# Reordering the opening of a four-layer graph kernel: chunked adjacency, weights from a second queue, table load moved

### Which function is being tuned?

```python
# x (16,512,128), adj (16,512,512), all float32
def L0(x, adj, eps, W1, b1, W2, b2):              # W1 128x256, W2 256x128
    h = (1.0 + eps) * x + einsum('bnm,bmd->bnd', adj, x)
    return relu(h @ W1 + b1) @ W2 + b2

def L1(x, adj, ...):
    h = relu(bn1(conv1(x)))                       # 1x1 convolution
    h = bn2(conv2(h))                             # 17 taps along the nodes, 128 -> 128
    x_conv = relu(h + x)
    s = x @ w_se.T + b_se
    A = exp(-squared_distance(s)) * adj
    x_nmp = A @ relu(x @ w_msg.T + b_msg)
    return gru(concat(x_conv, x_nmp), x)          # w_ih 384x256, w_hh 384x128

x = layernorm(x + L0(x, adj, ...))
x = layernorm(x + L1(x, adj, ...))
x = layernorm(x + L2(x, adj, ...))                # attention with batch norms over the batch
x = layernorm(x + L3(x, adj, ...))                # attention with row-normalised weights
```

### Which lines change?

The adjacency of element 0 comes in four transfers of 128 rows, each with a semaphore of its own, and `aggregate(0)` waits for each as it gets to it. x in feature-major form (`xT`) is issued behind them, with its own semaphore. `w1`, `cols` and `scal` are issued by ScalarE on its own queue instead of by SyncE, with the semaphore `s_first`; ScalarE then runs a one-element Relu on a constant before it waits. VectorE splits `w1` and makes `h0` before it computes the batch-norm constants. TensorE does the three small constant products after `hid(0)` and no longer ahead of it. The low part of the 17-tap weights is made after `finish_x1(0)`, and both parts of `w_ih` within iteration 0, behind the distance rows; TensorE has waits of its own for them. The second adjacency is issued without the wait for the first.

```diff
@@ -279,12 +279,15 @@
         SE = slice(64, P)
 
         s_w = sem("s_w")
+        s_first = sem("s_first")
+        s_chunk = [sem(f"s_chunk{c}") for c in range(C)]
         s_adj = sem("s_adj")
         s_adj2 = sem("s_adj2")
         s_w2 = sem("s_w2")
         s_w3 = sem("s_w3")
         s_split = sem("s_split")
         s_x = sem("s_x")
+        s_xf = sem("s_xf")
         s_pre = sem("s_pre")
         s_prep = sem("s_prep")
         s_half = sem("s_half")
@@ -349,7 +352,7 @@
         PA = [yk[:].rearrange("p c d -> p (c d)"), x2k[:].rearrange("p c d -> p (c d)"), x1T[:, 0, :], x1T[:, 1, :]]
 
         block = ctx.enter_context(nc.Block())
-        N_WLOAD = 13
+        N_WLOAD = 10
         PRE_STEPS = 6 + 3 + RSQRT_STEPS + 4
         GATES = 4
         S_STEPS = 7
@@ -499,17 +502,17 @@
 
             def load_x(b):
                 sp.dma_start(xk[:], x_tok[b].rearrange("(c p) d -> p c d", p=P)).then_inc(s_x, 16)
-                sp.dma_start(xT[:], x_fm[b]).then_inc(s_x, 16)
-
-            load_x(0)
-            load_adj(0)
-
-
-            for dst, src in ((col[:], cols), (sc[:, :], scal.rearrange("(a r) -> a r", a=1).broadcast_to((P, 2))),
-                             (raw(0, 2 * D), w1), (l2w[:], l2_w), (l3w[:], l3_w), (ident[:], ident_in),
+                sp.dma_start(xT[:], x_fm[b]).then_inc(s_xf, 16)
+
+            sp.dma_start(xk[:], x_tok[0].rearrange("(c p) d -> p c d", p=P)).then_inc(s_x, 16)
+            for c in range(C):
+                sp.dma_start(adj[:, adj_slot(0), c, :], adj_t[0, c * P:(c + 1) * P, :]).then_inc(s_chunk[c], 16)
+            sp.dma_start(xT[:], x_fm[0]).then_inc(s_xf, 16)
+
+            for dst, src in ((l2w[:], l2_w), (l3w[:], l3_w),
                              (w2s[:], w2.rearrange("(h p) d -> p h d", p=P)),
                              (row[:, :, :], rows.rearrange("(a r) d -> a r d", a=1).broadcast_to((P, len(ROWS), D))),
-                             (mask[SE, :], masks), (wse[:], w_se), (wmsg[:], w_msg),
+                             (ident[:], ident_in), (wse[:], w_se), (wmsg[:], w_msg), (mask[SE, :], masks),
                              (l2wt[:, 0:D], l2_wt), (l3wt[:], l3_wt)):
                 sp.dma_start(dst, src).then_inc(s_w, 16)
             sp.dma_start(raw(12 * D, TAPS * D).rearrange("p (k d) -> p k d", d=D), conv2).then_inc(s_w2, 16)
@@ -517,7 +520,6 @@
                              (raw(6 * D, 6 * D).rearrange("p (q g) -> p q g", q=2),
                               w_ih.rearrange("(q p) g -> p q g", p=P))):
                 sp.dma_start(dst, src).then_inc(s_w3, 16)
-            sp.wait_ge(s_adj, 16)
             load_adj(1)
 
             def store_x2(b):
@@ -537,7 +539,7 @@
                     sp.wait_ge(s_split, N_SPLIT)
                 if not first:
                     if not last:
-                        sp.wait_ge(s_adj, 16 * (t + 1))
+                        sp.wait_ge(s_adj, 16 * t)
                         load_adj(t + 1)
                     store_x2(t - 1)
                     store_wh(t - 1)
@@ -622,11 +624,11 @@
         def _(pool):
             pool.wait_ge(s_w, 16 * N_WLOAD)
 
-            pool.wait_ge(s_pre, PRE_STEPS)
+            pool.wait_ge(s_pre, 6)
 
             def make_xb(b):
 
-                pool.wait_ge(s_x, 32 * (b + 1))
+                pool.wait_ge(s_x, 16 * (b + 1))
                 pool.wait_ge(s_agg, b + 1)
                 pool.tensor_tensor(xk[:], xk[:], row[:, RI["b2"]:RI["b2"] + 1, :].broadcast_to((P, C, D)),
                                    ALU.add).then_inc(s_xb, 1)
@@ -737,8 +739,12 @@
 
         @block.scalar
         def _(act):
-            act.wait_ge(s_w, 16 * N_WLOAD)
-            act.wait_ge(s_pre, PRE_STEPS)
+            for dst, src in ((raw(0, 2 * D), w1), (col[:], cols),
+                             (sc[:, :], scal.rearrange("(a r) -> a r", a=1).broadcast_to((P, 2)))):
+                act.dma_start(dst, src).then_inc(s_first, 16)
+            act.wait_ge(s_pre, 6)
+            act.activation(lr[:, 0:1], zero[:, 0:1], ACT.Relu)
+            act.wait_ge(s_first, 16 * 3)
 
             def hidden(b):
                 for h in range(2):
@@ -813,6 +819,8 @@
 
             hidden(0)
             x1_t(0, 0, False)
+            act.wait_ge(s_w, 16 * N_WLOAD)
+            act.wait_ge(s_pre, PRE_STEPS)
             iterations(act, iteration)
             x2_t(B - 1)
 
@@ -952,12 +960,43 @@
             pre.did(dve.memset(zero4[:], 0.0))
             pre.did(dve.memset(c1w[:, 0:PAD], 0.0))
             pre.did(dve.memset(c1w[:, PAD + N:], 0.0))
-            dve.wait_ge(s_w, 16 * N_WLOAD)
+            dve.wait_ge(s_first, 16 * 3)
             pre.wait()
 
             pre.did(dve.tensor_scalar(eps1[:], sc[:, 0:1], 1.0, None, ALU.add))
-
             pre.did(dve.tensor_scalar(AT[:, 0, 0:P], ones[:], col[:, CI["W_b"]:CI["W_b"] + 1], None, ALU.mult))
+
+            def split_hi(i):
+
+                (hi, lo), at = SPLITS[i]
+                dve.tensor_copy(flat_of(hi), raw(at, hi_size(hi))).then_inc(s_split, 1)
+
+            def split_lo(i, done):
+
+                (hi, lo), at = SPLITS[i]
+                dve.wait_ge(s_split, done)
+                dve.tensor_tensor(flat_of(lo), raw(at, hi_size(hi)), flat_of(hi).bitcast(F32),
+                                  ALU.subtract).then_inc(s_split, 1)
+
+            split_hi(0)
+            split_lo(0, 1)
+            pre.wait()
+
+            def make_h0(b):
+                dve.wait_ge(s_agg, b + 1)
+                if not (isinstance(b, int) and b == 0):
+                    dve.wait_ge(s_c1l, 5 * b)
+                dve.wait_ge(s_xf, 16 * (b + 1))
+                if not (isinstance(b, int) and b == 0):
+                    dve.wait_ge(s_hid, 2 * b)
+                dve.scalar_tensor_tensor(out=h0T, in0=xT[:], scalar=eps1[:, 0:1], in1=bank[4][:],
+                                         op0=ALU.mult, op1=ALU.add).then_inc(s_h0, 1)
+                dve.wait_ge(s_h0, b + 1)
+                dve.tensor_copy(h0p[0][:], h0T).then_inc(s_h0p, 1)
+                dve.wait_ge(s_h0p, 2 * b + 1)
+                dve.tensor_tensor(h0p[1][:], h0T, h0p[0][:].bitcast(F32), ALU.subtract).then_inc(s_h0p, 1)
+
+            make_h0(0)
             pre.did(dve.tensor_tensor(half_b[:], col[:, CI["b_ih_r"]:CI["b_ih_r"] + 2],
                                       col[:, CI["b_hh_r"]:CI["b_hh_r"] + 2], ALU.add))
             rsqrt(dve, pre, bnv[:], bnr[:], bnt[:], col[:, CI["bn1_v"]:CI["bn1_v"] + 2], LN_EPS)
@@ -973,35 +1012,12 @@
             pre.did(dve.tensor_tensor(bnbi[:], col[:, CI["bn1_b"]:CI["bn1_b"] + 2], bnt[:], ALU.subtract))
             pre.did(dve.tensor_scalar(half_b[:], half_b[:], 0.5, None, ALU.mult))
             pre.end()
-            def split(i, done):
-
-                (hi, lo), at = SPLITS[i]
-                w = raw(at, hi_size(hi))
-                hi, lo = flat_of(hi), flat_of(lo)
-                dve.tensor_copy(hi, w).then_inc(s_split, 1)
-                dve.wait_ge(s_split, done + 1)
-                dve.tensor_tensor(lo, w, hi.bitcast(F32), ALU.subtract).then_inc(s_split, 1)
-
             def add_taps():
                 taps = raw(12 * D, (TAPS + PAIRS) * D).rearrange("p (k d) -> p k d", d=D)
                 of_pair = taps[:, 0:2 * PAIRS, :].rearrange("p (j r) d -> p j r d", r=2)
                 dve.tensor_tensor(taps[:, TAPS:, :], of_pair[:, :, 0, :], of_pair[:, :, 1, :],
                                   ALU.add).then_inc(s_split, 1)
                 dve.wait_ge(s_split, 3)
-
-            def make_h0(b):
-                dve.wait_ge(s_agg, b + 1)
-                if not (isinstance(b, int) and b == 0):
-                    dve.wait_ge(s_c1l, 5 * b)
-                dve.wait_ge(s_x, 32 * (b + 1))
-                if not (isinstance(b, int) and b == 0):
-                    dve.wait_ge(s_hid, 2 * b)
-                dve.scalar_tensor_tensor(out=h0T, in0=xT[:], scalar=eps1[:, 0:1], in1=bank[4][:],
-                                         op0=ALU.mult, op1=ALU.add).then_inc(s_h0, 1)
-                dve.wait_ge(s_h0, b + 1)
-                dve.tensor_copy(h0p[0][:], h0T).then_inc(s_h0p, 1)
-                dve.wait_ge(s_h0p, 2 * b + 1)
-                dve.tensor_tensor(h0p[1][:], h0T, h0p[0][:].bitcast(F32), ALU.subtract).then_inc(s_h0p, 1)
 
             def make_x1(b):
                 dve.wait_ge(s_y, b + 1)
@@ -1055,6 +1071,9 @@
                                                     scalar=mask[SE, k + 1:k + 2], in1=Sx[SE, :],
                                                     op0=ALU.mult, op1=ALU.add))
                 st.end()
+                if first:
+                    split_hi(4)
+                    split_lo(4, 10)
                 if not first:
                     make_x2(t - 1)
                 dve.wait_ge(s_msg, t + 1)
@@ -1068,7 +1087,10 @@
                     if c == 2 and not first:
                         finish_x2(t - 1)
                     dve.wait_ge(s_exp, C * t + c + 1)
```

(50 more changed lines are left out.)

### What does the profiler show before the change?

The page is one execution under the profiler, slowest core; times in us unless marked ns, Lnnn a source line. Parts: engine busy times, 40 slices in busy tenths (PEclk is TensorE's granted clock), DMA queues, the critical chain, the costliest instruction groups (busy, mean ns, idle before and its releaser), DMA issues.

```text
span 900.5 us, 15152 instructions
## 1 busy us (share of the span) xinstructions
PE 813.4 (90%) x4369; PEld 612.7 (68%) x4369; DVE 698.6 (78%) x1878; ACT 443.9 (49%) x854; POOL 373.2 (41%) x486
## 2 busy tenths in 40 slices
PE   3699999999999999999999987573799999879995
PEld 1377687777778768768767865463587877556662
DVE  3648679779779778877977965699599999758895
ACT  0233333342443342433334333398688888368873
POOL 0134323324324423432332430000777777148996
PEclk9699999999999999999999999555699999969998
DMA  7020220220221121022022000430032324133432
GB/s 235 24 70 1 95 87 8 93 93 12 82 93 36 58 93 61 32 93 90 3 93 93 12 12 24 159 135 12 12 106 70 105 70 140 58 95 129 141 94 59
DMA packets 49165, 67.02 MB, mean 74 GB/s; under 512 B 3632, under 2 KB 21872, under 8 KB 49008
## 3 DMA queue, kind: packets, MB, share of 16 engines
q1 hardware_dynamic: 49136, 66.69, 22.6%
HBM read 49.86 MB, written 16.81 MB: 74 GB/s over the span
## 4 chain that ended last, share of the span: by engine, by line
PE 81%; DVE 9%; issue 4%; POOL 2%; ACT 1%; DMA 1%; SPq 0%; POOLq 0%; DVEq 0%; ACTq 0%
PE bank L1380 35%; PE bank L1384 9%; PE wide L1380 9%; PE bank L1386 8%; PE bank L1385 8%; DVE st L1194 5%; PE bank L1574 3%; PE wide L1384 2%; PE wide L1386 2%; PE wide L1385 2%; PE bank L1390 2%; PE wide L1390 2%; DMA adj<-adj_t 1%; DVE nmax L1242 0%; POOL c_lo L647 0%
## 5 line engine op out<-in xcount | busy, mean ns | idle before, releaser
L1384 PE MATMUL bank<-c_hi,conv_hi 128*128 128x256 f32 x416 | 122.2, 294 | 1.4 <-POOL c_lo L647 1.3
L1386 PE MATMUL bank<-c_hi,conv_lo 128*128 128x256 f32 x416 | 117.8, 283 | 0.0
L1385 PE MATMUL bank<-c_lo,conv_hi 128*128 128x256 f32 x416 | 117.4, 282 | 0.0
L1384 PEld LDWEIGHTS bank<-c_hi,conv_hi 128*128 128x128 f32 x416 | 79.3, 191 | 11.3 <-issue 7.1
L1385 PEld LDWEIGHTS bank<-c_lo,conv_hi 128*128 128x128 f32 x416 | 79.1, 190 | 0.6
L1386 PEld LDWEIGHTS bank<-c_hi,conv_lo 128*128 128x128 f32 x416 | 79.1, 190 | 0.0
L783 ACT ACTIVATE AT<-bank 128x512 f32<-128x512 f32 x48 | 27.1, 606 | 94.3 <-PE bank L1380 94.3
L1380 PE MATMUL bank<-adj,xk 128*128 (+1 forms) x128 | 59.9, 612 | 10.2 <-DMA adj<-adj_t 10.2
L690 POOL TENSOR_TENSOR AT<-AT,hidT 128x512 f32<-128x512 f32 x32 | 41.2, 1287 | 63.4 <-DVE d L1226 63.4
L87 POOL TENSOR_TENSOR na_y<-na_v,power 128x4 f32<-128x4 f32 x16 | 16.5, 1031 | 114.5 <-DVE na_v L81 114.5
L1380 PE MATMUL bank<-adj,AT 128*128 128x512 f32 x128 | 60.3, 616 | 0.0
(11 more groups left out here) (301 smaller groups left out, 2330.0 us busy)
## 6 DMA issues: line engine op xcount, KB each, us to landing
adj<-adj_t SPq DMA_DIRECT2D x21, 1024.0 KB, 7.0
xk<-x_tok SPq DMA_DIRECT2D x16, 256.0 KB, 2.9
xT<-x_fm SPq DMA_DIRECT2D x16, 256.0 KB, 3.1
x_dram<-c1w SPq DMA_DIRECT2D x16, 256.0 KB, 2.0
wh_dram<-whk SPq DMA_DIRECT2D x16, 256.0 KB, 2.1
ebc<-ei_dram SPq DMA_DIRECT2D x16, 256.0 KB, 3.5
whk<-wh_dram SPq DMA_DIRECT2D x16, 256.0 KB, 2.7
hp_dram<-nT SPq DMA_DIRECT2D x16, 256.0 KB, 2.0
```

The costliest lines, as they stand in the source:

```text
L1384: pe.matmul(out_, w[0], x[0], start=start, stop=False)
L1385: pe.matmul(out_, w[0], x[1], start=False, stop=False)
L1386: return pe.matmul(out_, w[1], x[0], start=False, stop=stop)
```

### How long did it take before?

| what | value |
|---|---|
| median of three executions | 900.54 us |
| the profiled execution's own time | 902.36 us |
| span of the profiled execution | 900.5 us |
| PE busy / DVE busy | 813.4 us (90%) / 698.6 us (78%) |
| ACT busy / POOL busy | 443.9 us (49%) / 373.2 us (41%) |
| chain that ended last, by engine | PE 81%, DVE 9%, issue 4%, POOL 2%, ACT 1%, DMA 1% |
| mean granted PE clock | 0.927 |
| DVE in the opening: tap sums / high, low part of the 17-tap weights | 1.22 us / 1.83, 3.49 us |
| matmul of conv1 in element 0 begins | 41.09 us |
| first matmul of the 17-tap convolution of element 0 begins | 46.05 us |

### What was predicted before the run?

Until about 46 us the kernel was taken as bound by one chain's latency, then by TensorE, busy without a gap. From 900.5 us, 9.9 saved in the opening and 0.5 given back made 891.1 us, range 888.3 to 895.0.

### What happened to the run time?

New time over old: 0.9902, so faster.

The changed kernel takes 891.22 us, the median of four executions (890.23 to 891.77), against 899.97 us for the kernel before in the four executions of the same comparison. The ratio is 0.9902 (95% interval 0.9884 to 0.992): 8.75 us faster.

What follows compares the result with a forecast made beforehand.

Steps and rivals of the forecast that it cites:

- The saving reaches the end one for one: Whole kernel: TensorE is busy without a gap from about 46 us, so the opening's saving reaches the end nearly one for one.
- h0 near 11 us in place of 19.10, a gain of 8.1: Opening: four chunks start aggregation near 4.5 us, ending near 10.7; h0 then begins near 11 instead of 19.10, gaining 8.1.
- yk at 20.5 us, set by VectorE's work: Opening, behind h0: VectorE does constants, tap sums and high taps before adding yk at 20.5 instead of 29.05; gain 8.5.
- The splits leave the path ahead of the norm: Ahead of the norm at 33.96 us: w_ih splits (0.96 and about 0.5) leave, gain 9.9; low taps (3.49) fit under transpose.
- The table load leaves the chain: Opening, ahead of yk: the table load of 1.28 us leaves the chain, but VectorE's work sets yk.
- 0.5 us given back in iteration 0: Iteration 0: VectorE gets the 1.5 us of w_ih back; slack absorbs most, 0.5 us is given back.

### Why was the prediction right?

The forecast was 891.1 us with a range of 888.3 to 895.0; the kernel measured 891.22, 8.75 us below the kernel before. The main cause stands: the first 46 us were one serial chain of latencies. The change lets h0 of the first element begin at 11.69 us and not at 19.10, takes another 1.5 us of weight splits from the front of the norm (9.07 us by then), and the loop behind it, in which TensorE is full, carries the distance on: the message add of element 1 begins 8.78 us earlier.

That the forecast came within 0.12 us is in part luck. It expected 9.4 us to be saved, and 8.75 were; but it took them from 900.5 us, the span of one profiled execution, where the kernel before measured 899.97 in the comparison. The two errors nearly cancel.

**The saving reaches the end one for one: right up to the last element.** These are VectorE's message adds of element 1, of the kernel before:

```profile
82.60 0.69 DVE L1063 TENSOR_TENSOR msg<-bank,row 128x512 f32<-128x512 f32 x1
```

and of the changed kernel:

```profile
73.82 0.69 DVE L1082 TENSOR_TENSOR msg<-bank,row 128x512 f32<-128x512 f32 x1
```

At the last of the 16 elements the distance is still 8.4 us (538.89 against 530.52). Behind it the two profiles go apart for another reason, told below.

**h0 near 11 us in place of 19.10, a gain of 8.1: right in kind, 0.7 us too much.** It began at 11.69. The first chunk let TensorE begin at 5.26 us, not 4.5, and the eight matmuls took 6.33 us with a wait between chunks. Of the 7.41 us that h0 gained, 4.67 are the earlier end of the aggregation (16.26 to 11.59 us). The other 2.74 are what stood between the aggregation and h0: the small products, their copies and the split of w1. These are gone from there, and h0 follows the aggregation by 0.10 us.

A part of the 2.74 us no step of the prediction had. In the kernel before GpSimd's add to xk began just ahead of the low part of w1, and that subtraction took 1.45 us:

```profile
17.63 1.26 POOL L631 TENSOR_TENSOR xk<-xk,row 128x512 f32<-128x512 f32 x1 [17.19 <-DVE half_b L974]
17.72 1.45 DVE L983 TENSOR_TENSOR w_lo<-adj,w_hi 128x256 fp32r<-128x256 f32 x1
```

In the changed kernel it is done at 7.33 us, before the add, in 0.42:

```profile
7.33 0.42 DVE L978 TENSOR_TENSOR w_lo<-adj,w_hi 128x256 fp32r<-128x256 f32 x1
```

So 1.0 us of the gain at h0 is a collision that went away there; 0.4 us of it came back at the cast behind h0.

**What held h0 back: two gates, and the step named them without weighing them.** One is the landing of the adjacency, the other the wait for all 13 small loads with the constants and the w1 split behind it. With the four transfers alone in the old kernel the aggregation started 4.4 us earlier but h0 only 1.5 us (17.60), and the kernel gained 0.6 us (interval -0.7 to 2.3). With chunks and the short wait for three loads, but the constants still ahead of h0, h0 came at 13.29 us. Between those two kernels h0 moves by 4.3 us. In the first of them VectorE sat idle for 11.49 us until the last of the 13 loads, and then had the constants and the w1 split (1.7 us with the collision) to do; in the second all but a few copies were done under the aggregation. No kernel changes the short wait by itself, so that it is the largest piece is read from these traces and not shown by a run of its own. Moving the constants behind h0 gives 1.6 us more at h0. With the adjacency whole, but issued ahead of xT, h0 came at 13.96 and the kernel took 892.72 us: the cut into four is worth 2.3 of the 7.4 us at h0 and 0.5 us at the message add of element 1, where that kernel had TensorE at its higher clock in the first layer and the changed kernel had not. By the medians it is 1.5 us, with intervals that overlap. It was the smaller part, though it is the most visible edit.

**yk at 20.5 us, set by VectorE's work: right in kind, 0.9 us too early.** It began at 21.44, at the end of the cast of the taps. The later h0 is 0.7 us of the miss; from h0 to yk the forecast gave 9.5 us, and it took 9.75. That the second figure is so close is luck again. By an estimate from the rows of the kernel before, VectorE has some 8.0 us of work in that stretch, and the changed kernel has two things more that the step did not name: the cast behind h0 took 0.84 us in place of 0.43, as GpSimd's add to xk now runs beside it (11.77 to 13.03 us), and VectorE waited 1.43 us for TensorE's three small products, which stand behind the first layer.

**The splits leave the path ahead of the norm: right, and worth more than the 1.5 us that the sum counted for them.** The sum counted the 0.96 and 0.5 us of w_ih and said that the taps' 3.49 us fit under the transpose; it did not say what they would cost if left. They do fit: the first matmul of conv1 follows the transpose by 5.97 us, as in the kernel before (5.96). With both put back into the changed kernel it took 897.05 us, 5.8 us more. In the old kernel deferring them gained 2.1 us, since there yk waited 5.17 us for TensorE and VectorE's work was covered. That is the interaction in this change: the earlier data moved the limit of the opening from TensorE to VectorE, and the deferral is what keeps VectorE from handing the gain back.

**The table load leaves the chain: true of the chain, and worth nothing by itself.** With the table load at its old place and the first weights on SyncE's queue again, the kernel took 890.87 us and yk began at 21.80 us. The prediction had added nothing for it either, since VectorE was to set yk. The Trainium skill, "ScalarE activation tables: per-element evaluation and per-set limits", section "What a function is on this engine", gives 1283 ns for a table load; the trace has 1.28 us at both places.

**0.5 us given back in iteration 0: in the right range.** It was 0.3 us by element 1: the transpose came 9.07 us earlier, the 17-tap convolution 8.89 and the message add 8.78. The message adds of elements 1 to 15 lie between 8.3 and 8.9 us earlier.

What stays open is the end of the loop. The profiled spans differ by 10.9 us where the last message adds differ by 8.4, and 1.5 us of that come in the last iteration (the statistics of its closing norm begin at 552.38 us, in the kernel before at 562.22). There TensorE is busy for only 1.8 of 5 us, in every kernel. In the 5 us behind that, up to the last message add, its granted clock was 1.00 in the changed kernel and in the one with the table load and the queue put back, but 0.67 in the kernel before, 0.50 with the adjacency whole, 0.72 with the splits put back and 0.70 with the constants ahead of h0. From the last message add to those statistics the last three lost 1.6 to 2.2 us more against the changed kernel, and this is much of what they lost by the medians beyond their openings (1.5 against 0.5, 5.8 against 2.8, 3.3 against 1.3 us). At least in part it goes with the execution. Of the six executions of the kernel with the table load and the queue put back, four had a mean granted clock of 0.936 or 0.937 and took 889.42 to 891.86 us, and two had 0.926 and 0.928 and took 893.75 and 893.96. So differences of 1 to 3 us between these medians say little about an edit, and whether the opening has a part in this clock was not tried.

### What carries over to other kernels?

When an opening is a chain of latencies, list for its first operation every semaphore that it waits for, and split off those that it does not need: by the traces, waiting on one semaphore for 13 small loads held the first element back by more than loading the 1 MB matrix whole did. An earlier start moves the limit to another engine, so ask what that engine has to do ahead of its next link and defer that too; the four transfers alone gained 0.6 us and the deferral alone 2.1, and together with the short wait they gained 8.75. Before a difference of 1 or 2 us between two such kernels is put down to an edit, compare the clock that their traces had in the same stretch of work. A table load or a second queue is worth moving only if the engine behind it would have waited.

### What did the runs show of the hardware?

VectorE's cast of 128x512 took 0.43 us with GpSimd quiet and longer when GpSimd's add from SBUF had begun ahead of it: 0.84 us in the changed kernel and 1.35 us when it began 0.19 us behind the add. When the cast was first (begun 0.16 us ahead of the add, with the splits put back), it kept its 0.43 us and the add took 1.39 us in place of 1.26; then it was the subtraction of h_lo behind the cast that took 1.63 us in place of 0.69. The subtraction of w_lo in the kernel before took 1.45 us in place of 0.42. In each the slowed VectorE operation ended 0.3 us after the add did, the subtraction of h_lo 0.5 us. The operation that makes h0 itself reads the matmul's result from PSUM and only x from SBUF; beside the same add it took 0.75 us, against 0.73 without. GpSimd loses in the same way: its subtraction for x_lo took 2.16 us in place of 1.26 when VectorE's 3.48 us subtraction for the taps had begun ahead of it.

The Trainium skill, "SBUF — State Buffer", section "SBUF: two separate sides", says that the two engines share a port pair as an exclusive lock, taken by a VectorE operation in a 2-port mode, or with two inputs in SBUF when the GpSimd operation reads SBUF, and by a GpSimd operation, and that the one that starts first holds it for its whole instruction; these durations agree with it.

TensorE's clock in the opening is not the same in kernels that do nearly the same work. Between 15 and 25 us the granted clock was 1.00 with the whole adjacency, 0.84 in the changed kernel and 0.50 with the constants ahead of h0. Of two levels, 1.2 and 2.4 GHz, a pass of the first layer (512 columns) took 0.43 us at the lower and 0.23 at the higher, and the second product 3.78 against 2.05 us. No run shows what decides the level. With the whole adjacency TensorE had aggregated from 8.00 to 13.9 us without a wait between its matmuls and ran the first layer at the higher level; the kernel before had done the same from 10.25 to 16.3 us and ran it at the lower. The changed kernel and the one with the splits put back are alike up to the first layer, and ran it at the lower and at the higher level.
